# Another buffer for B, later q' stores, and another order of score chunks in an attention and feed-forward layer

**Profile.** How to read it: one execution, slowest core, us unless ns; L and a number is a source line. 1 busy time by engine, 2 the same in 40 slices (tenths; PEclk the granted TensorE clock), 3 DMA queues, 4 the chain that set the end, 5 groups by cost and what they waited for, 6 DMA issues and landing times.

```text
span 1089.0 us, 14287 instructions; the slowest of 8 cores (1086.3 to 1089.0 us)
## 1 busy us (share of the span) xinstructions
PE 1060.9 (97%) x5226; PEld 496.4 (46%) x5304; DVE 349.9 (32%) x723; ACT 317.0 (29%) x518; POOL 101.9 (9%) x175
## 2 busy tenths in 40 slices
PE   6999999999999999999999999999999999999996
PEld 2654444444444444444444444444444444444444
DVE  0762842334433333344333322006103300330033
ACT  1474431333332233333322313203520243023300
POOL 7520000000000000000000330001000000000000
PEclk9999999999999999999999999999999999999998
DMA  9999993433344444333349999984202220220012
GB/s 124 165 185 200 157 200 66 107 81 88 75 96 88 107 107 107 90 82 73 95 88 143 149 161 201 169 173 116 79 1 78 72 45 1 67 74 15 1 47 70
DMA packets 152868, 110.05 MB, mean 101 GB/s; under 512 B 117600, under 2 KB 128096, under 8 KB 152800
## 3 DMA queue, kind: packets, MB, share of 16 engines
q0 software_dynamic: 31120, 62.94, 29.7%
q1 hardware_dynamic: 121680, 46.20, 21.0%
HBM read 88.69 MB, written 25.17 MB: 105 GB/s over the span
## 4 chain that ended last, share of the span: by engine, by line
PE 86%; DMA 7%; DVE 3%; issue 2%; POOL 1%; SPq 1%; ACT 0%; another core or an unknown queue 0%; DVEq 0%; POOLq 0%; ACTq 0%
PE pAll L116 86%; DMA xn<-xr 4%; DMA wkb<-wk 1%; DVE st L277 1%; DVE st L279 1%; DMA pT<-pb 1%; SPq L112 1%; DVE xn L294 0%; DMA xnT<-xn 0%; POOL wqb L110 0%; POOL wkb L110 0%; DVE pb L631 0%; ACT h1b L825 0%; DVE mva L281 0%
## 5 line engine op out<-in xcount | busy, mean ns | idle before, releaser
L116 PE MATMUL pAll<-xnT,qt 128*128 128x512 bf16 x1024 | 225.4, 379 | 2.1 <-DMA xnT<-xn 2.1
L116 PE MATMUL pAll<-xn,pT 128*128 128x512 bf16 x1006 | 222.3, 379 | 2.6 <-DMA pT<-pb 1.7
L116 PE MATMUL pAll<-x2T,w1b 128*128 128x512 bf16 x1002 | 221.1, 379 | 1.2
L116 PEld LDWEIGHTS pAll<-xnT,qt 128*128 128x128 bf16 x1024 | 100.0, 98 | 123.2 <-issue 3.1
L116 PEld LDWEIGHTS pAll<-xn,pT 128*128 128x128 bf16 x1024 | 100.1, 98 | 122.5 <-issue 1.9
L116 PEld LDWEIGHTS pAll<-x2T,w1b 128*128 128x128 bf16 x1024 | 99.8, 98 | 119.9 <-issue 0.6
L600 DVE TENSOR_REDUCE nmx<-pAll 128x1 f32<-128x1024 f32 x64 | 78.0, 1222 | 179.6 <-PE pAll L116 179.6
L606 ACT ACTIVATE pb<-pAll,nmx 128x1024 bf16<-128x1024 f32 x64 | 71.3, 1114 | 170.4 <-DVE nmx L600 170.4
L116 PE MATMUL pAll<-w2b,h1a 128*128 128x512 bf16 (+1 forms) x518 | 112.6, 372 | 0.7 <-issue 0.2
L116 PE MATMUL pAll<-w2b,h1b 128*128 128x512 bf16 (+1 forms) x519 | 112.4, 372 | 0.5
L958 ACT ACTIVATE x2r<-x2r,nm 128x1024 f32<-128x1024 f32 x15 | 17.2, 1148 | 214.0 <-DVE nm L956 214.0
(11 more groups left out here) (91 smaller groups left out, 605.0 us busy)
## 6 DMA issues: line engine op xcount, KB each, us to landing
xf<-xo POOLq DMA_DIRECT2D x16, 512.0 KB, 4.4
x2s<-xf POOLq DMA_DIRECT2D x16, 512.0 KB, 2.9
w1b<-w POOLq DMA_DIRECT2D x8, 1024.0 KB, 23.3
w2b<-w POOLq DMA_DIRECT2D x8, 1024.0 KB, 61.9
x2r<-x2s POOLq DMA_DIRECT2D x16, 512.0 KB, 4.8
y<-yt SPq DMA_DIRECT2D x15, 512.0 KB, 2.7
xn<-xo POOLq DMA_DIRECT2D x16, 256.0 KB, 29.1
xn<-xr POOLq DMA_DIRECT2D x16, 256.0 KB, 58.3
```

Source lines behind the costliest of these rows:

```text
L116: e.matmul(o, l, m, start=f, stop=s), after, sig)
```

**Starting point.**

- time, median: 1091.08 us (lowest 1089.34)
- profiled execution, its own time: 1090.57 us
- its span: 1089.0 us on the slowest core, 1086.3 us on the fastest
- TensorE busy: 1060.9 us, 97% of the span
- VectorE / ScalarE / GpSimd busy: 32% / 29% / 9%
- granted TensorE clock: 0.997 to 0.998 on every core
- q' stores: four of 1,024 KB, from 61.9 to 144.6 us

**Computes.**

```python
def layer(x):                       # x: (4, 4096, 1024) float32
    x = x + _layernorm(attn(_layernorm(x)))
    return x + _layernorm(ffn(_layernorm(x)))

def attn(x):                        # one head over 4096 keys
    y = jnp.einsum('bsh,oh->bso', x, W_qkv).reshape(*x.shape, 3)
    q, k, v = (y[..., 0], y[..., 1], y[..., 2])
    scores = jnp.einsum('bqh,bkh->bqk', q, k) / sqrt(1024)
    ctx = jnp.einsum('bqk,bkh->bqh', softmax(scores), v)
    return jnp.einsum('bsh,oh->bso', ctx, W_out)

def ffn(x):                         # hidden size 4096
    p = softmax(x @ router_w)       # 8 outputs, the top 2 kept, normalized to sum 1
    s = combine(p).sum(-1)
    return (gelu(x @ w1 + b1) @ w2 + b2) * s
```

**Patch.** B is written over A (the range `AM`) instead of a range of its own, and the x, x2, y and normalized-row buffers, which lay over A, move to the range where B was. B's evictions then no longer wait for the q' stores of groups 1 and 2, whose staging buffers lie in the old range; these two stores are issued on the SP queue after the last key transposition, behind that of group 3, and the loads of x wait for them instead. Key tiles 16 and 17 are transposed by DMA instead of TensorE. In the pipeline's start, the score chunks stand in the order (0,0), (0,1), (0,2), (1,0), (0,3), and then (1,1), (1,2), (1,3), (2,0), (2,1) before context 0; here (i,c) is chunk c of query tile i. The loads of q' and x for tile 2 are issued earlier, tile 0's context copy and product with B come after two chunks of tile 2 instead of three.

```diff
--- before.py
+++ after.py
@@ -20,7 +20,7 @@
 NKT = 32
 FF = 4096
 NFC = 32
-NTP = 18
+NTP = 16
 
 ENGINES = ("sync", "gpsimd", "vector", "scalar", "tensor")
 SEM_OF = {"vector": "vS", "scalar": "sS", "tensor": "tS", "gpsimd": "gS"}
@@ -140,20 +140,20 @@
     wvb = at("wvb", HC * H, BF16, T1)
     wob = at("wob", HC * H, BF16, T2)
     am = at("am", HC * H, BF16, AM)
-    bm = at("bm", HC * H, BF16, BM)
+    bm = at("bm", HC * H, BF16, AM)
     qst = [at(f"qst{n}", 4 * H, BF16, o)
            for n, o in enumerate((ST, BM, BM + 8 * KB))]
     pb = [at(f"pb{p}", TKV, BF16, T1 + p * 8 * KB) for p in range(2)]
     pT = [at(f"pT{p}", NKT * 128, BF16, T2 + p * 8 * KB) for p in range(2)]
-    xf = [at(f"xf{p}", H, F32, AM + p * 4 * KB) for p in range(3)]
-    xnb = [at(f"xnb{p}", H, BF16, AM + 12 * KB + p * 2 * KB) for p in range(2)]
+    xf = [at(f"xf{p}", H, F32, BM + p * 4 * KB) for p in range(3)]
+    xnb = [at(f"xnb{p}", H, BF16, BM + 12 * KB + p * 2 * KB) for p in range(2)]
     ub = [at(f"ub{p}", H, BF16, ST + p * 2 * KB) for p in range(2)]
     uT = [at(f"uT{p}", H, BF16, ST + 4 * KB + p * 2 * KB) for p in range(2)]
     qt = [at(f"qt{p}", H, BF16, QT + p * 2 * KB) for p in range(2)]
     x2T = [at(f"x2T{p}", HC * 512, BF16, T1 + p * 8 * KB) for p in range(2)]
-    h1 = [at("h1a", 16 * 512, BF16, T2), at("h1b", 16 * 512, BF16, BM)]
-    x2r = [at(f"x2r{p}", H, F32, AM + p * 4 * KB) for p in range(2)]
-    yt = [at(f"yt{p}", H, F32, AM + 8 * KB + p * 4 * KB) for p in range(2)]
+    h1 = [at("h1a", 16 * 512, BF16, T2), at("h1b", 16 * 512, BF16, AM)]
+    x2r = [at(f"x2r{p}", H, F32, BM + p * 4 * KB) for p in range(2)]
+    yt = [at(f"yt{p}", H, F32, BM + 8 * KB + p * 4 * KB) for p in range(2)]
     b2b = at("b2b", H, F32, ST)
 
     small = [SM]
@@ -466,9 +466,11 @@
         free[b] = A(lambda e: e.copy(o, s), [tok, war])
         toks.append(free[b])
 
-    def store_q(g, toks):
+    t_qo = []
+
+    def store_q(g):
         d = DS(qs[4 * g:4 * g + 4].rearrange("k p f -> p k f"),
-               qst[g % 3][:, :].rearrange("p (k f) -> p k f", k=4), toks)
+               qst[g % 3][:, :].rearrange("p (k f) -> p k f", k=4), t_qo[g])
         for k in range(4):
             t_qs[4 * g + k] = d
 
@@ -485,7 +487,7 @@
                      wob[:, c * H + half * 512:c * H + (half + 1) * 512],
                      c == 0, c == HC - 1, aft, c == HC - 1)
         o = bm[:, hc * H + half * 512:hc * H + (half + 1) * 512]
-        free[b] = A(lambda e: e.copy(o, bank[b]), [tok, t_qs[4], t_qs[8]])
+        free[b] = A(lambda e: e.copy(o, bank[b]), [tok])
         t_bm.append(free[b])
 
 
@@ -544,8 +546,9 @@
             q_out(g, j, b, q_part(g, j, b, 0, 4), toks)
             if g < 3 and j in (0, 2, 4, 6):
                 transpose_x(4 * (g + 1) + j // 2)
-        if g < 3:
-            store_q(g, toks)
+        t_qo.append(toks)
+        if g == 0:
+            store_q(0)
         if g == 1:
             load_q(0)
             load_q(1)
@@ -554,11 +557,10 @@
         if n in (1, 3, 6, 8, 11, 13, 15):
             norm_next()
         form_b(n)
-        if n in (1, 3):
-            transpose_x(NQT + n // 2)
     norm_apply()
     t_bmm = Q.now("tensor")
-    store_q(3, toks)
+    for g in (3, 1, 2):
+        store_q(g)
 
 
     t_xf = {}
@@ -567,26 +569,21 @@
     t_ctx, t_ub, t_uT, t_out = {}, {}, {}, {}
     t_x2, t_x2s, t_xnb, t_xns = {}, {}, {}, {}
     t_rstd = {}
-    pair_free = {}
-    out_free = [free[6], free[7]]
+    pair_free = {p: [free[2 * p], free[2 * p + 1]] for p in range(4)}
+    out_free = []
 
     def load_x(i):
         t_xf[i] = DG(xf[i % 3][:, :], xo[i * 128:(i + 1) * 128, :],
-                     [t_x2s.get(i - 3), t_xnb.get(i - 3), t_qs[NQT - 1]])
-
-    def scores(i, c):
+                     [t_x2s.get(i - 3), t_xnb.get(i - 3), t_qs[4], t_qs[8]])
+
+    def scores(i, c, pr=None):
         p = i % 2
-        wide = i in (1, NQT - 1) and c == 2
-        pr = 3 if wide else c % 2
-        aft = [t_qt[i]]
+        wide = i == NQT - 1 and c == 2
+        if pr is None:
+            pr = 3 if wide else c % 2
+        aft = [t_qt[i]] + (out_free if wide else pair_free[pr])
         if i == 0:
-            aft += t_xT[8 * c:8 * c + 8]
-        if i == 0 and c < 2:
-            aft += [free[2 * pr], free[2 * pr + 1]]
-        elif wide:
-            aft += out_free
-        else:
-            aft.append(pair_free[pr])
+            aft = aft + t_xT[8 * c:8 * c + 8]
         for j in range(HC):
             for hf in range(2):
                 k = c * 1024 + hf * 512
@@ -602,9 +599,10 @@
                [tok, t_cf.get(i - 2)])
         o = pb[p][:, c * 1024:(c + 1) * 1024]
         l = lsm[:, p * 4 + c:p * 4 + c + 1]
-        pair_free[pr] = t_exp[(i, c)] = A(
+        t_exp[(i, c)] = A(
             lambda e: e.activation(o, pair[pr], AF.Exp, bias=n, accum_out=l),
             [mx, t_bmm, t_cf.get(i - 2), t_pT.get(i - 2)])
+        pair_free[pr] = [t_exp[(i, c)]]
         if wide:
             out_free[:] = [t_exp[(i, c)]]
 
@@ -645,7 +643,7 @@
                 if hf == 0 and kb == 0:
                     aft = [t_pT[i], t_ub.get(i - 1)]
                     if i == 0:
-                        aft += [free[4], free[5]]
+                        aft += pair_free[2]
                 tok = MM(bank[4 + hf], pT[p][:, kb * 128:(kb + 1) * 128],
                          xn[:, kb * H + hf * 512:kb * H + (hf + 1) * 512],
                          kb == 0, kb == NKT - 1, aft,
@@ -764,27 +762,45 @@
                                                        p=128),
                 [t_rows[n]]))
 
+
+
     load_x(0)
     load_x(1)
-    for c in range(4):
-        scores(0, c)
+    scores(0, 0, 0)
+    scores(0, 1, 1)
+    scores(0, 2, 3)
+    scores(1, 0, 2)
+    scores(0, 3, 0)
+    load_q(2)
+    load_x(2)
     softmax_tail(0)
     rescale(0)
     transpose_p(0)
-    for i in range(NQT - 3):
-        if i >= 1:
-            copy_u(i - 1)
-            transpose_u(i - 1)
-        scores(i + 1, 0)
-        scores(i + 1, 1)
+    scores(1, 1, 1)
+    scores(1, 2, 3)
+    scores(1, 3, 2)
+    out_free[:] = pair_free[3]
+    softmax_tail(1)
+    rescale(1)
+    scores(2, 0)
+    scores(2, 1)
+    context(0)
+    transpose_p(1)
+    for i in range(1, NQT - 3):
+        copy_u(i - 1)
+        transpose_u(i - 1)
+        if i > 1:
+            scores(i + 1, 0)
+            scores(i + 1, 1)
         scores(i + 1, 2)
-        if i >= 1:
-            out_proj(i - 1)
-            finish_a(i - 1)
-        scores(i + 1, 3)
+        if i == 1:
+            scores(i + 1, 3)
+        out_proj(i - 1)
+        finish_a(i - 1)
+        if i > 1:
+            scores(i + 1, 3)
         load_q(i + 2)
-        if i >= 1:
-            finish_b(i - 1)
+        finish_b(i - 1)
         load_x(i + 2)
         softmax_tail(i + 1)
         rescale(i + 1)
```

**Forecast.** TensorE, busy for 97% of the span, was taken to bound the kernel. At most 4.7 us of waits and transposes less 1.0 us of new wait gave 3.7 us gained: 1087.3 us, between 1084.5 and 1090.5 us.

**Effect.** About level: a run takes 0.26% less time than it did.

The kernel after takes 1087.46 us (median), the kernel before 1090.38 us over the same comparison: a ratio of 0.9974, 95% interval 0.9966 to 0.9982, or 2.9 us less. The change is small but clear of noise. The medians in this document are over all executions, including the few in which the cores of one die or of both ran slower at a lower granted clock; the ratios and the averages of core spans leave those out. The spans of the single cores tell more than the time alone. The reported time is 1.5 to 1.6 us above the slowest core's span in every kernel of this study, so it follows the slowest core.

The account below looks back on a forecast made before the run.

Parts of the forecast that it names:

- At most 2.1 + 1.7 + 0.9 = 4.7 us to win.: Pipeline start and formation of B: key wait 2.1 us, probabilities wait 1.7 us, two transpose blocks 0.9 us, at most 4.7 us.
- The key wait vanishes, behind a chunk of 3.5 us and with the stores out of the way.: Tile 0's last score chunk: its 2.10 us wait vanishes, behind a 3.5 us tile 1 chunk, with two stores moved.
- The probabilities' transposition is issued at about 156.7 us and context 0 is due at 167.7.: Before context 0: five chunks (17.4 us) leave tile 0's transposition 11.0 us, against the 9.1 us from 156.20 to 165.31.
- 1 us of new wait, from stores and x loads that fall on the transposition.: At context 0: three stores end near 156 us, x loads fall on the transposition; 1 us wait likeliest, 0 to 4 possible.
- the strongest way to end slower: Tile 0's probabilities: stores and x loads stretch the transposition to 16 us or more, uncovered wait outgrows gain, about 1093 us.

**Why the prediction was right, and which of its terms were not.**

The main cause of the measured 2.9 us: the new order of score chunks, with the loads that were moved along with it, removed TensorE's two waits at the start of the attention pipeline, for the last transposed keys and for the first tile's transposed probabilities. With that order alone in the kernel before, the time fell from 1090.6 to 1088.4 us. About 1.0 us more came from two blocks of transposes that TensorE no longer does: with these two tiles back on TensorE the kernel after took 1088.6 us instead of 1087.5 us.

- **"At most 2.1 + 1.7 + 0.9 = 4.7 us to win."** This is the term that was mis-sized. The 0.9 us was right (1.0 us measured for the mean core). The two waits, 3.8 us, were read on the slowest core of one execution. On the other seven cores of the same execution they were 0, 0.4, 0.4, 0.6, 0.8, 0.9 and 2.7 us. The mean core's span fell by only 1.9 us, of which 1.0 us is the transposes. The time fell by more than that, 2.9 us, because it is that of the slowest of eight cores, and removing a wait that differs from core to core also draws the cores together: the slowest lay 1.8 us above the mean before, 0.8 us with the new order alone and 0.9 us with the whole change. What the slowest core can win is bounded by the next slowest. In the execution read for the forecast one core waited for neither keys nor probabilities: it had begun the products with A at 42.8 us, where the core that waited 3.8 us had begun them at 40.8 us, and its span was 1087.6 us against 1089.0 us. By that row at most 1.4 + 0.9 = 2.3 us were to be won there (an estimate that takes the rest of each core's span as unchanged).
- **"The key wait vanishes, behind a chunk of 3.5 us and with the stores out of the way."** Right in what happened; the reasons are of unequal weight. The chunk alone suffices as long as TensorE transposes 18 tiles, though with a margin of about half a microsecond on the core with the latest keys. On top of the new order the moved stores and the new place of B bring nothing by themselves (1088.6 us with them, 1088.4 us without, at 18 tiles); they are what makes it possible to give two more tiles to DMA. With 16 tiles and the stores early, the wait returned on seven cores, up to 2.3 us, and the time was 1090.3 us. What moving the stores would bring with the old order and 18 tiles was not run.
- **"The probabilities' transposition is issued at about 156.7 us and context 0 is due at 167.7."** Measured on core 0: issued at 157.3 us, context 0 at 168.1 us, without a wait.
- **"1 us of new wait, from stores and x loads that fall on the transposition."** It did not come. The forecast took 5.5 us for each store and put the end of three near 156 us; from the issue of the first store to the first x load it was 11.6 to 13.5 us on the eight cores instead of 16.5, and the x loads went out at 150.5 to 153.6 us, 3.5 to 6.5 us ahead of the transposition. The transposition took 7.4 to 9.4 us to land on the eight cores, somewhat longer than the 6.7 to 8.8 us before, but within the 11 us that five chunks left it. The danger was real, only covered: with the old order, which leaves four chunks (13.9 us) instead of five (17.4 us) after tile 0's last, the late stores and x loads cost waits of 0.6 to 4.2 us on every core, and 1094.7 us in all.

So 3.7 us were forecast and 2.9 us measured: a wait of one core taken for that of the program (too much by about 1.8 us) was partly offset by a new wait that did not arise (1.0 us). The range held the time. That the forecast time, 1087.3 us, lies within 0.2 us of the measured one is in part luck: these two errors work against each other, and the 1091.08 us from which it starts was 0.7 us above the kernel before's median in the comparison.

The forecast saw the strongest way to end slower in a transposition of 16 us or more, for about 1093 us. The old order with everything else of the change took 1094.7 us, but by another path. In the profiled execution (1092.6 us) the transposition took 11.5 us at most, and the cores waited 0.6 to 4.2 us for it; four of them, after waits of 2.8 to 4.2 us, then ran below full clock and lost another 1.3 to 1.7 us. The Trainium skill, page "TensorE: Matmul & The Clock Gate", Part 1, says that an idle TensorE falls to 1.2 GHz and comes back after sustained work. The traces agree for the longer waits: with the old chunk order, a core whose wait of 4.2 us ended at 165.5 us was granted a mean clock of 0.70 from 164 to 168 us, 0.88 in the next 4 us, and then 1.00. After waits of 2.22 and 2.73 us on other cores the next matmuls took no longer than elsewhere.

**What to carry to other kernels.**

A wait in the profile of the slowest core is that core's; before it goes into a sum, read the same wait on the other cores, since the time of a program is won only down to its next slowest core. Where a transfer is late by a little, independent work of the same engine can be put ahead of its use: here that alone took 2.3 us off the time, with the transfers as late as before. Whether earlier transfers would have done the same under the old order was not run. The parts of such a change depend on each other: two more tiles by DMA were worth about 1.0 us with the stores moved and cost 1.9 us without (the latter against a kernel that also had B in its old place).

**What the runs showed of the hardware.**

- A short wait of TensorE can cost more than itself, but not always. After waits of 2.25, 2.27, 2.77, 3.33, 3.86 and 4.21 us the next group of 64 to 96 matmuls took 1.3 to 1.7 us more than elsewhere (the 62 to 64 matmuls of a context 15.1 to 15.7 us instead of 13.8 to 14.0 us); after waits of 2.22 and even 2.73 us it did not. The length of the wait alone does not decide it.
- One DMA transposition of 128 rows by 4,096 probabilities took 6.7 to 7.1 us to land where the first of three 512 KB x loads had been issued 7.4 to 10.5 us ahead of it (the kernel before with the new order), 7.4 to 9.4 us where 3.5 to 6.5 us ahead (the kernel after), 7.9 to 10.5 us where 2.1 to 3.1 us ahead, and 11.5 us where the three were issued within a microsecond of it (both in the kernel after with the old order). The lead is not all that counts: in the kernel before, with 6.0 to 6.4 us, it took 6.7 to 8.8 us, and no run moved the x loads alone.
